# The order of the prologue on four engines, in a two-layer attention and mixture-of-experts kernel

### What is the reference?

```
x = x + focused_linear_attention(layernorm(x), ctx)   # relu, squares, cubes; ctx is 2 x 77 x 128
x = x + moe(layernorm(x))      # 8 experts, top 2; every expert is computed: val * silu(gate), 128 -> 2*256 -> 128
x = x + softmax_attention(layernorm(x), ctx)
x = x + ternary_ffn(layernorm(x))                     # 128 -> 512 -> 128, gelu

# focused feature map of the queries q (and of the keys):
q = (relu(q) + EPS) / softplus(scale)
q = q**3 / norm(q**3) * norm(q)      # sums of squares and of sixth powers; their ratio's root
```

### What was edited?

On VectorE the variance of part 2 moves from behind `keys_end` to behind `keys_ratio`; its shift and one of its four normalised rows stand ahead of the second cube; the cube of part 2 moves between the two rests `xn2_rest`. ScalarE makes the other three rows ahead of `ctx1_reads`, and `w_hi(1)` moves behind part 2's square. TensorE takes three of part 2's four sums of squares ahead of the first pair's turn and the fourth behind it, puts the first expert's first chunk for pair 0 ahead of pair 1's turn, and runs two of the `keep_warm` calls in another bank, without the wait for `v1_ready` ahead of them.

```diff
@@ ScalarE: ln0_apply
                 act.wait_ge(ln0_shift_ready, which + 1)
-                for t in range(t0, t1):
+                act.wait_ge(ln_ready[i], 1)
+                for t in range(t0 + 1, t1):
                     nc.scalar.activation(ln_out[i][:, t, :], ...
@@ ScalarE: order
             for k in (0, 1):
                 q_sixth(k)
-            ctx1_reads()
             ln0_apply(2, 0)
             xn1_columns(2)
-            w_hi(1)
+            ctx1_reads()
             q_first(2)
             q_square(2)
+            w_hi(1)
             for k in (0, 1):
                 xn2_rounded(k)
@@ VectorE: order
             keys_ratio()
+            ln_var_sum(ln0(2, 0))
+            q_third(0)
             values()
-            q_third(0)
             keys_end()
-            ln_var_sum(ln0(2, 0))
+            ln0_shift_end(2, 0)
+            ln_end(x_in[1], ln0(2, 0), 0, 1)
             q_third(1)
             kv_mask()
             att0_begin(0)
-            ln0_shift_end(2, 0)
             att0_begin(1)
...
-            for k in (0, 1):
-                xn2_rest(k)
+            xn2_rest(0)
             q_third(2)
+            xn2_rest(1)
@@ TensorE: order (sum_squares takes a range of tiles, first_expert_up takes one pair k and one chunk c)
             for k in (0, 1):
                 att0_products(k)
             ln_T(expert_ps[1], ln0(2, 0))
-            pe.wait_ge(v1_ready, 1)
-            keep_warm(val_ps[1], WARM[3])
+            keep_warm(expert_ps[0], WARM[3])
             q_project(2)
-            keep_warm(val_ps[1], WARM[4])
+            keep_warm(expert_ps[0], WARM[4])
+            sum_squares(2, range(0, TILES - 1))
             pe.wait_ge(att0_read, 1)
             ln_T(xn2T_ps[0], ln0(0, 1), *PARTS0[0][1:])
-            sum_squares(2)
+            sum_squares(2, range(TILES - 1, TILES))
+            first_expert_up(0, 0)
             pe.wait_ge(att0_read, 2)
             ln_T(xn2T_ps[1], ln0(1, 1), *PARTS0[1][1:])
-            first_expert_up()
+            first_expert_up(0, 1)
+            for c in range(CHUNKS_PER_EXPERT):
+                first_expert_up(1, c)
             att0_products(2)
```

More of the change, by code:

```diff
@@ L1059, in q_project, with sum_squares @@
                                  start=True, stop=True).then_inc(q_ps_ready, 1)
-            def sum_squares(k):
+            def sum_squares(k, tiles=None):
                 h, t0, t1 = PARTS0[k]
@@ L1066, in sum_squares @@
                     pe.wait_ge(kvh_ready, 1)
-                for t in range(t0, t1):
+                for t in tiles or range(t0, t1):
                     nc.tensor.matmul(att0_ps[k][0][:, t - t0:t - t0 + 1], q_sq[h][:, t * P:(t + 1) * P], ones[:, 0:1],
@@ L1118, in up, with first_expert_up @@
                     nc.tensor.matmul(ps, hi, xn2_lo[h][:, :], start=False, stop=True).then_inc(done, 1)
-            def first_expert_up():
+            def first_expert_up(k, c):
                 pe.wait_ge(w_lo_ready, 1)
@@ L1126, in first_expert_up @@
                 pe.wait_ge(v1_ready, 1)
[L1127 to L1138, removed]
+                pe.wait_ge(xn2_hi_ready, k + 1)
+                both = ((gate_ps[c][:, cols0(k)], FFN + c * P, gate_ready), (val_ps[c][:, cols0(k)], c * P, val_ready))
+                for ps, col, _done in both:
+                    nc.tensor.matmul(ps, w1_lo[:, 0, col:col + P], xn2_hi[0][:, cols0(k)], start=True, stop=False)
+                    nc.tensor.matmul(ps, w1_hi[:, 0, col:col + P], xn2_hi[0][:, cols0(k)], start=False, stop=False)
+                pe.wait_ge(xn2_lo_ready, k + 1)
+                for ps, col, done in both:
+                    last = nc.tensor.matmul(ps, w1_hi[:, 0, col:col + P], xn2_lo[0][:, cols0(k)], start=False, stop=True)
+                    if k == 1:
+                        last.then_inc(done, 1)
             def chunk_up(n):
```

### Where does the old version spend its time?

How to read it: one execution, slowest core, us unless ns; L and a number is a source line. 1 busy time by engine, 2 the same in 40 slices (tenths; PEclk the granted TensorE clock), 3 DMA queues, 4 the chain that set the end, 5 groups by cost and what they waited for, 6 DMA issues and landing times.

```text
span 119.3 us, 2263 instructions
## 1 busy us (share of the span) xinstructions
PE 114.4 (96%) x762; PEld 102.6 (86%) x762; DVE 81.8 (69%) x300; ACT 58.8 (49%) x117; POOL 28.8 (24%) x37
## 2 busy tenths in 40 slices
PE   6999999999999999999999999999999998999991
PEld 6979869989899898998988989889898897687990
DVE  0588696359998778497666697837557779898311
ACT  4687775764433333525242150793504286793840
POOL 1246685133472570000000030000000034405200
PEclk9999999999999999999999999999999999999999
DMA  3999300433200000000000000000000000000022
GB/s 91 331 337 383 122 8 0 132 92 100 71 5 3 0 0 0 5 3 0 0 0 0 0 5 0 0 0 0 0 8 0 0 0 0 0 0 5 0 91 85
DMA packets 3610, 5.61 MB, mean 47 GB/s; under 512 B 528, under 2 KB 1808, under 8 KB 3600
## 3 DMA queue, kind: packets, MB, share of 16 engines
q1 hardware_dynamic: 3456, 5.47, 13.6%
q10 hardware_dynamic: 144, 0.00, 0.1%
HBM read 4.95 MB, written 0.52 MB: 46 GB/s over the span
## 4 chain that ended last, share of the span: by engine, by line
PE 82%; DVE 8%; ACT 3%; DMA 3%; issue 1%; DVEq 0%
PE expert_ps L1163 23%; PE gate_ps L1115 6%; PE val_ps L1118 6%; PE gate_ps L1118 6%; PE gate_ps L1116 6%; PE val_ps L1115 6%; PE val_ps L1116 6%; PE side L1241 3%; DMA vec<-vecs 3%; DVE ln_stats L613 2%; PE side L993 2%; PE val_ps L1000 1%; PE side L1103 1%; ACT ln_out L409 1%; ACT s_exp L499 1%
## 5 line engine op out<-in xcount | busy, mean ns | idle before, releaser
L489 ACT ACTIVATE silu_g<-gate_ps 128x512 f32<-128x512 f32 x32 | 19.0, 597 | 40.6 <-PE gate_ps L1118 39.8
L1163 PEld LDWEIGHTS expert_ps<-w_sb,gated 128*128 128x128 f32 x248 | 30.0, 192 | 1.2
L1163 PE MATMUL expert_ps<-w_sb,gated 128*128 128x128 f32 x248 | 30.1, 275 | 0.0
L793 DVE TENSOR_TENSOR gated<-val_ps,silu_g 128x512 f32<-128x512 f32 x32 | 21.9, 688 | 8.3 <-PE val_ps L1118 6.4
L312 POOL TENSOR_TENSOR ln_rstd<-ln_var,neg_half_power 128x2 f32<-128x2 f32 (+1 forms) x12 | 10.2, 852 | 64.9 <-DVE ln_var L620 60.6
L804 DVE SCALAR_TENSOR_TENSOR x<-expert_ps,route,x 128x128 f32<-128x128 f32 x54 | 15.2, 344 | 9.1 <-PE expert_ps L1163 5.5
L1115 PE MATMUL gate_ps<-xn_hi,w_lo 128*128 128x512 f32 x30 | 13.2, 440 | 0.0
L329 POOL TENSOR_TENSOR w_lo<-w_raw,w_hi 128x512 fp32r<-128x512 f32 x8 | 10.2, 1282 | 7.1 <-ACT w_hi L380 6.4
L1118 PE MATMUL val_ps<-xn_lo,w_hi 128*128 128x512 f32 x30 | 11.8, 393 | 0.0
L1118 PE MATMUL gate_ps<-xn_lo,w_hi 128*128 128x512 f32 x30 | 11.8, 392 | 0.0
L1116 PE MATMUL gate_ps<-xn_hi,w_hi 128*128 128x512 f32 x30 | 11.8, 392 | 0.0
(11 more groups left out here) (224 smaller groups left out, 195.3 us busy)
## 6 DMA issues: line engine op xcount, KB each, us to landing
w_raw<-w SPq DMA_DIRECT2D x8, 256.0 KB, 4.8
w_sb<-w SPq DMA_DIRECT2D x8, 128.0 KB, 4.8
x_in<-x SPq DMA_DIRECT2D x2, 256.0 KB, 4.1
tw_raw<-ternary_w SPq DMA_DIRECT2D x1, 512.0 KB, 6.2
small<-pack SPq DMA_DIRECT2D x1, 402.0 KB, 6.0
small<-pack SPq DMA_DIRECT2D x1, 333.0 KB, 3.3
out<-y SPq DMA_DIRECT2D x1, 256.0 KB, 2.0
out<-y SPq DMA_DIRECT2D x2, 128.0 KB, 1.7
```

Of the source, the lines that this page charges most:

```text
L489: nc.scalar.activation(silu_g[n % SG][:, :], gate_ps[n % 2][:, :], ACT.Silu).then_inc(silu_ready, 1)
L793: nc.vector.tensor_tensor(gated[n % SW][:, :], val_ps[n % 2][:, :], silu_g[n % SG][:, :], ALU.mult).then_inc(gated_ready, 1)
L1163: last = nc.tensor.matmul(expert_bank(g, t)[:, t * P:(t + 1) * P], gated[(CHUNKS_PER_EXPERT * g + c) % SW][:, t * P:(t + 1) * P], w2_sb[:, ...
```

### How long did it take before?

| | us |
|---|---|
| median of 3 runs (121.04 to 122.43) | 121.05 |
| the profiled execution's own time | 121.06 |
| its span | 119.3 |
| TensorE busy (share of the span) | 114.4 (96%) |
| VectorE busy | 81.8 (69%) |
| ScalarE busy | 58.8 (49%) |
| GpSimd busy | 28.8 (24%) |

### Did it help?

Change in run time: +1.4%.

| | before | after |
|---|---|---|
| median of 6 runs, us | 121.08 (121.02 to 122.43) | 123.37 (121.96 to 123.77) |
| ratio of the two, 95% interval | | 1.0143 (1.0076 to 1.021) |
| the profiled execution's own time, us | 121.06 | 123.39 |
| its span, us | 119.3 | 121.6 |
| its mean granted TensorE clock | 1.00 | 0.986 |

What follows compares the result with a forecast made beforehand. TensorE was taken to set the end from about 9 to 22 us, waiting on a chain through other engines. Squares 0.1 to 0.35 late plus some 0.2 lost gave 0.3 to 0.7, likeliest 0.45: 121.5 us, between 120.6 and 122.2.

Steps and rivals of the forecast that it cites:

- the late cube's: Prologue, VectorE's second cube waiting for the early root: products slip 0.3 to 0.5 us, part 2's squares 0.1 to 0.35 late.
- The early root makes the second cube late: GpSimd root at 11.3 to 11.6 us; VectorE's cube waits, starting 11.7 to 12.0; TensorE's products slip 0.3 to 0.5.
- Part 2's squares come 0.1 to 0.35 us late: Second half's turns follow the slipped products, ending at 15.0 to 15.2 us against 14.88; squares 0.1 to 0.35 late.
- Some 0.2 us lost: Before the first expert: ScalarE's rounding, about 0.4 us, lies open with one quarter of the sums, 0.24, covering it.
- The forecast's other outcome: Not slower, near 120.7 us: root takes 1.01 us, pair 1's wait hides, squares half a microsecond early; no separate chance given.
- the row's 1.05: The 1.05 us that the forecast cites from TensorE's timeline for part 2's sums of squares, three quarters counted as 0.72.

### Why was the prediction wrong?

The forecast was 121.5 us, between 120.6 and 122.2, from 0.3 to 0.7 us lost in the prologue. The median came out at 123.37, 2.29 us above the kernel before. The direction was right. Of the two losses that were forecast the late cube's was no larger than said and the other more than twice as large, and TensorE's clock, the largest part of the difference, had no term at all.

The main cause of the measured outcome has two parts. At the same TensorE clock the change costs 0.95 us (121.97 against 121.02 us), and all of it comes from two steps: with the second cube put back ahead of the wait for the root, and TensorE's order around the first pair's turn put back too, the kernel took 121.04 us against 121.00 of the kernel before. The rest of the difference of the medians, 1.34 us, is the clock: in four of the changed kernel's six runs the mean granted clock was 0.986, in the profiled one of them because TensorE's clock stood at half from about 13.2 to 16.5 us. Such a run takes 1.44 us more (123.41 against 121.97), and the median falls among these, while five of the six runs of the kernel before took 121.02 to 121.12 us, about its time at the full clock, and one 122.43. On which of the two times a median of six runs lands is in part luck, as 26 of 58 later runs of the kernel before fell too.

- **The early root makes the second cube late: the mechanism held, the size came out smaller.** The forecast was a root at 11.3 to 11.6 us, a cube at 11.7 to 12.0 against 11.23 before, and products 0.3 to 0.5 us late. The profiled run of the changed kernel has the root's end at 11.40, the cube at 11.77 after a wait of 0.55 us on VectorE, and the products at 13.27 instead of 12.90, which looks like a hit. But that run was late by some 0.13 us before the change acts, and its clock had fallen when the products began. At the full clock, in the changed kernel with two passes of unread matmuls in TensorE's wait, the cube starts at 11.62 and the products at 13.09, 0.19 us late.
- **Part 2's squares come 0.1 to 0.35 us late, so the early rows gain nothing: the direction held.** At the full clock, in the same kernel, their sums start at 18.38 us, and before at 18.32: 0.06 late. In time, with TensorE's order put back and the cube still late, the kernel lies 0.23 us above the one before at the full clock (121.25, a single run, against 121.02) and 0.18 at the other (122.54 against 122.36), within the forecast. Putting the cube back is worth 0.21 us there (121.25 against 121.04) and 0.40 with the new order on TensorE (121.97 against 121.57). The forecast's other outcome, near 120.7 us if the products do not slip, did not come even where that condition was met: with both steps put back the products start at 12.86 and part 2's squares are ready 0.37 us early, but TensorE waits 0.44 us for pair 0's rows, and the time is that of the kernel before.
- **"Some 0.2 us lost" at the first expert: failed.** This is the mis-sized term. TensorE's new order costs 0.53 us with the cube early (121.57 against 121.04) and 0.72 with it late (121.97 against 121.25). The forecast counted only the part of ScalarE's rounding that one quarter of the sums does not cover. That part is 0.45 us in the trace, not 0.2: from the end of pair 0's turn at 19.48 us to the first expert at 20.05 it is 0.57 us, of which the rounding itself takes 0.38, and the quarter, which ends at 19.60, covers 0.12 of it and not 0.24. The forecast also left out the turns: pair 0's turn used to run while TensorE waited for part 2's squares, and now stands behind them, so TensorE waits 0.51 us for the squares with nothing to do and does the turn afterwards. From the start of the sums to the end of the first expert it is 23.29 - 18.38 = 4.91 us, where it was 22.38 - 18.32 = 4.06. Of the 0.85 us between them 0.45 is the wait for the rounding, 0.11 more lies ahead of the first expert, and 0.29 inside it, where pair 1's turn now stands between its chunks. This split is read from two traces; the runs show the sum only, as all of TensorE's order was put back at once.
- **The sum.** The two terms, 0.1 to 0.35 and 0.2 us, add up to 0.3 to 0.55; nothing in the forecast gives its upper end of 0.7. Its 0.72 and 0.24 us for three quarters and one quarter of the sums are parts of 0.96; of the row's 1.05 they would be 0.79 and 0.26, which changes little.
- **TensorE's clock: a term was missing.** The forecast says nothing of it, and so takes it to be the same on both sides. The profile of the kernel before shows a full clock everywhere, but that is one of two outcomes: the kernel before ran with the fallen clock in 26 of 58 later runs, at 122.4 us instead of 121.0. A range for the median of a few runs would have had to hold that second time as well.

Whether the change itself makes the fall more frequent stays open. The clock fell in 4 of 6 runs of the changed kernel, in 9 of 10 with only TensorE's order put back, in 9 of 12 with only the cube put back, and in 5 of 12 with both. That speaks for an influence, but TensorE's wait of 0.27 us at 12.5 us, which was suspected, cannot be all of it: with the cube put back the wait is gone and the clock fell none the less, and the kernel before falls without such a wait. The traces also part earlier than any place where the change acts. In the three profiled runs that fell at about 13 us, four matmuls at about 5 us took 0.97 to 1.06 us; in four that did not fall they took 0.60. The eighth, the kernel before with two passes of unread matmuls between its sums of sixth powers, has 1.06 there and no fall at 13 us. With one profiled run of each kernel this is a hint and not a proof.

### What carries over to other kernels?

Work that waits, when it is moved forward in one engine's program, makes everything behind it in that program wait too, here the second cube for 0.55 us: before an early start is counted as a gain, look at what now stands behind its wait, and at which other chain ends last where the two meet. A short operation that runs inside another's wait is free only there; moved behind that wait it is paid, and if another engine's answer to it is needed at once, so is the wait for that engine (here 0.45 us). Where the runs of a kernel fall into two groups, split them by the granted clock before comparing medians.

### What did the runs show of the hardware?

TensorE's clock fell to half for some 3 us in the middle of an almost fully busy stretch. In the profiled run of the changed kernel the longest wait in the 3 us ahead of the fall was 0.27 us, and in the kernel before with two reads moved on ScalarE, whose TensorE order is that of before, the clock was 0.83 from 12.8 to 13.2 us and 0.50 from 13.2 to 16.4 although TensorE was busy for 0.35 of the first 0.40 us and all of the rest. The busy time of a trace does not tell the two outcomes apart: from 10.2 to 13.2 us it is 2.95 us in that run, and 2.93 in the profiled run of the kernel before, which kept its clock. The same kernel takes either time from one run to the next (32 of 58 runs of the kernel before at 121.0 us, 26 at 122.4). The Trainium skill, page "TensorE: Matmul & The Clock Gate", section "What's actually happening", says that a gate passes all or half of the clock's pulses by how busy TensorE has been recently. The traces agree with the two levels, 1.00 and 0.50.

Two passes of matmuls that nobody reads (four instructions, 0.5 us) between the sums of sixths went with a kept clock in 22 of 24 runs: 11 of 12 in the changed kernel and 11 of 12 in the kernel before, where 32 of 58 runs kept it without. In the kernel before a run that keeps the clock took 0.19 us more with them (121.19 against 121.00), and 0.14 more by the runs at 1.00 alone (121.14). Against a run that falls (122.35) a kept one with them is 1.16 us shorter.

The power of -1/2 of four columns on GpSimd took 1.27 us for part 2 in the kernel before and 1.01 us in the changed one, where it starts right behind the keys' root; the three later ones of the same size took 1.01 to 1.19 us in both. For two columns it took 0.70 to 0.76 us. What makes the difference between 1.01 and 1.27 is not shown.
